# Cross attention with layer norm: another place for the Q projection, and another order and other buffers for the last tiles

**Profiler page.** The page is one execution under the profiler, slowest core; times in us unless marked ns, Lnnn a source line. Parts: engine busy times, 40 slices in busy tenths (PEclk is TensorE's granted clock), DMA queues, the critical chain, the costliest instruction groups (busy, mean ns, idle before and its releaser), DMA issues. The chain is left out here.

```text
span 698.0 us, 13011 instructions
## 1 busy us (share of the span) xinstructions
PE 640.0 (92%) x4096; PEld 497.2 (71%) x4096; DVE 529.6 (76%) x1006; ACT 511.5 (73%) x1562; POOL 490.3 (70%) x641
## 2 busy tenths in 40 slices
PE   7989799999999999999999999999999999987454
PEld 4657487777868686877778686868777786865333
DVE  5667587878888878877889878788779888785444
ACT  4667688778877887887787788878788787774340
POOL 6234457897877777788977787777888786775551
PEclk9989999999999999999999999999999999999776
DMA  8532112222231222212222222222222211112112
GB/s 274 190 96 43 32 61 71 83 91 76 92 101 63 88 78 92 89 64 91 91 87 91 65 88 77 92 92 69 83 92 77 77 61 46 62 46 61 61 45 76
DMA packets 36563, 57.78 MB, mean 83 GB/s; under 512 B 8592, under 2 KB 9616, under 8 KB 36496
## 3 DMA queue, kind: packets, MB, share of 16 engines
q1 hardware_dynamic: 36496, 56.96, 24.7%
HBM read 39.53 MB, written 16.78 MB: 81 GB/s over the span
## 5 line engine op out<-in xcount | busy, mean ns | idle before, releaser
L406 ACT ACTIVATE pr<-pr,nm 128x77 f32<-128x77 f32 x1024 | 269.9, 351 | 53.1 <-DVE nm L526 52.9
L632 POOL TENSOR_TENSOR pn<-pr,rec 128x512 f32<-128x512 f32 x128 | 134.9, 1054 | 100.8 <-DVE rec L535 96.3
L520 DVE SCALAR_TENSOR_TENSOR pr<-msk,bank 128x308 f32<-128x308 uint8 x256 | 109.5, 469 | 66.2 <-PE bank L283 66.2
L328 PE MATMUL bank<-woh,ah 128*128 128x512 f32 x256 | 103.1, 403 | 15.3 <-DVE al L542 15.3
L533 DVE TENSOR_REDUCE sm<-pr 128x8 f32<-128x616 f32 x128 | 99.8, 780 | 19.1 <-ACT pr L406 18.9
L267 PE MATMUL bank<-xh,wqh 128*128 128x512 f32 x256 | 103.9, 406 | 2.2 <-DVE ql L508 1.3
L526 DVE TENSOR_REDUCE nm<-pr 128x8 f32<-128x616 f32 x128 | 101.8, 795 | 4.4
L328 PE MATMUL bank<-woh,al 128*128 128x512 f32 x256 | 102.4, 400 | 0.0
L328 PE MATMUL bank<-wol,ah 128*128 128x512 f32 x256 | 102.2, 399 | 0.0
L267 PE MATMUL bank<-xh,wql 128*128 128x512 f32 x256 | 101.0, 394 | 0.0
L267 PE MATMUL bank<-xl,wqh 128*128 128x512 f32 x256 | 100.2, 391 | 0.0
(11 more groups left out here) (55 smaller groups left out, 1081.2 us busy)
## 6 DMA issues: line engine op xcount, KB each, us to landing
xraw<-xT SPq DMA_DIRECT2D x64, 256.0 KB, 3.0
xres<-x SPq DMA_DIRECT2D x64, 256.0 KB, 2.7
out<-y SPq DMA_DIRECT2D x64, 256.0 KB, 2.0
wk_sb<-wk SPq DMA_DIRECT2D x4, 256.0 KB, 4.1
wq_raw<-wq SPq DMA_DIRECT2D x4, 256.0 KB, 5.8
wv_sb<-wv SPq DMA_DIRECT2D x1, 1024.0 KB, 5.5
wo_raw<-wo SPq DMA_DIRECT2D x1, 1024.0 KB, 6.2
ctx_sb<-ctxT SPq DMA_DIRECT2D x4, 154.0 KB, 3.3
```

The source lines that it names most:

```text
L328: last = nc.tensor.matmul(o[:], w[:, k, r * P:(r + 1) * P], s[:, k, :], start=(n == 0), stop=(n == 3 * KT - 1))
L406: last = nc.scalar.activation(s, s, ACT.Exp, bias=nm[:, t % 2, h:h + 1], scale=1.0)
L520: nc.vector.scalar_tensor_tensor(out=pr[:, 4 * g:4 * g + 4, :], in0=msk[:, b % 2, t % TB, :].unsqueeze(1).broadcast_to([P, 4, LK]), scalar ...
L632: nc.gpsimd.tensor_tensor(pn[:, half, 0:4, :].rearrange("p s (e k) -> p (s e) k", e=2), pr[:, hs, 0:KM], rec[:, t % 2, hs].unsqueeze(2).br ...
```

**Timings so far.**

| what | before |
|---|---|
| time, median of 3 runs | 698.63 us (698.15 to 702.37) |
| the profiled execution: its time, its span | 700.0 us, 698.0 us |
| TensorE (PE) busy | 640.0 us, 92% of the span |
| VectorE (DVE) busy | 529.6 us, 76% |
| ScalarE (ACT) busy | 511.5 us, 73% |
| GpSimd (POOL) busy | 490.3 us, 70% |
| granted clock of TensorE in 240 to 340 us, 670 to 698 us | 1.00, 0.74 |

**Computes.**

```python
# x: (4, 2048, 512)   ctx: (4, 77, 512)   mask: (4, 2048, 77)   16 heads of 32
q = (x @ wq)  split into heads;  k = (ctx @ wk), v = (ctx @ wv) likewise
scores = einsum('bhqd,bhkd->bhqk', q, k) / sqrt(32)
scores = where(mask, -inf, scores)
attn = einsum('bhqk,bhkd->bhqd', softmax(scores), v)
out = attn @ wo + x
return (out - mean(out)) / sqrt(var(out) + 1e-5) * gamma + beta
```

**Patch.** In the main loop `project_q(t + 4)` moves ahead of `weigh_v`: at a tile in SECOND to right behind the first two groups of scores, at a tile in FIRST from behind `transpose_p(t - 1, 1)` to ahead of `weigh_v`. The copies of Q and of the values on ScalarE and VectorE move along. The last four tiles leave the loops and are written out one by one on each engine, with other orders: before, the output projections of tiles 56 to 63 ran one or two to a tile. The last eight outputs get buffers of their own for the statistics, and their y is written over their z or into buffers no longer used (`wv_sb`, `xraw`) in place of the two of y. The last six outputs, not the last four, are finished on VectorE, in two steps of which the first no longer waits for GpSimd's deviation. The diff, without the hunks on the size of the statistics' buffers (8 more slots each), on SyncE's stores (the last eight stand in a loop of their own at the end, each waiting for its y alone) and on GpSimd's `deviation` and `gain_and_shift` (renamed buffers, and no wait for a buffer of another output in the last eight):

```diff
--- before.py
+++ after.py
@@ -27,15 +27,21 @@
 STEP_OF = {(t + r, half): e for e, (t, n, half) in enumerate(STEPS) for r in range(n)}
 E = len(STEPS)
 
-OUTPUTS = {t: (t - 5,) for t in range(5, T - 3)}
-OUTPUTS.update({T - 3: (T - 8, T - 7), T - 2: (T - 6, T - 5), T - 1: (T - 4,), T: (T - 3, T - 2, T - 1)})
-
-FIRST = {t: STEP_OF[t - 4, 0] for t in range(4, T, 4)} | {T - 2: E - 4}
-SECOND = {t: STEP_OF[t - 5, 1] for t in range(5, T, 4)} | {T - 1: E - 3}
-
-
-def outputs(t):
-    return OUTPUTS.get(t, ())
+FIRST = {t: STEP_OF[t - 4, 0] for t in range(4, T - 4, 4)}
+SECOND = {t: STEP_OF[t - 5, 1] for t in range(5, T - 4, 4)}
+LAG = 5
+LAST = T - 8
+VFIN = T - 6
+
+
+def slot(o):
+
+    return o % 2 if o < LAST else 2 + o - LAST
+
+
+def consts(o):
+
+    return 3 * o if o < VFIN else 3 * VFIN + 2 * (o - VFIN)
 
 
 def cross_attention_layernorm(nc, x, xT, ctxT, mask, wq, wk, wv, wo, gamma, beta, out):
...
@@ -108,6 +114,13 @@
         al = sb("al", [P, NG, D], f32r)
         qh, ql = (qh0, qh1), (ql0, ql1)
 
+        def z_of(o):
+
+            return z[:, o % 2] if o < VFIN else wv_sb[:, o - VFIN] if o < VFIN + KT else xraw[:, o - VFIN - KT]
+
+        def y_of(o):
+            return y[:, o % YS] if o < LAST else z_of(o)
+
         bank = [ctx.enter_context(nc.psum_tensor(f"bank{i}", [P, 512], f32)) for i in range(8)]
         SB, PTB, AVB, MB = bank[0:2], bank[2:4], bank[4:6], bank[6:8]
 
...
@@ -134,9 +148,11 @@
             sem(n) for n in ("g_z", "g_vz", "g_id", "g_xl", "g_norm", "g_c", "g_ap", "g_y"))
 
         misc = [("q", i) for i in range(4)]
-        for t in range(T + 2):
-            misc += [("o", o) for o in outputs(t)]
-            misc += [("q", t + 4)] if t + 4 < T else []
+        for t in range(T):
+            o = [("o", t - LAG)] if t >= LAG else []
+            q = [("q", t + 4)] if t + 4 < T else []
+            misc += q + o if t in SECOND else o + q
+        misc += [("o", o) for o in range(T - LAG, T)]
         place = {use: n for n, use in enumerate(misc)}
 
         def misc_bank(use):
...
@@ -332,39 +352,64 @@
 
             for i in range(4):
                 project_q(i)
-            for t in range(T):
+            for t in range(T - 4):
                 scores(t, (0, 1))
                 if t == 0:
                     project_v(0)
                 if t == 1:
                     pe.wait_ge(g_id, 2)
                 if t in SECOND:
+                    project_q(t + 4)
                     weigh_v(SECOND[t])
-                elif outputs(t):
-                    project_o(outputs(t)[0])
+                elif t >= LAG:
+                    project_o(t - LAG)
                 if t >= 1:
                     transpose_p(t - 1, 0)
                 scores(t, (2, 3))
                 if t < 3:
                     project_v(t + 1)
                 if t in SECOND:
-                    if t == 5:
+                    if t == LAG:
                         pe.wait_ge(a_w, KT + 1)
                         pe.wait_ge(v_w, KT + 1)
-                    project_o(outputs(t)[0])
-                for o in outputs(t)[1:]:
-                    project_o(o)
+                    project_o(t - LAG)
+                else:
+                    project_q(t + 4)
                 if t in FIRST:
                     weigh_v(FIRST[t])
+                if t >= 1:
                     transpose_p(t - 1, 1)
-                if t + 4 < T:
-                    project_q(t + 4)
-                if t >= 1 and t not in FIRST:
-                    transpose_p(t - 1, 1)
+
+            scores(T - 4, (0, 1))
+            project_o(T - 9)
+            transpose_p(T - 5, 0)
+            scores(T - 4, (2, 3))
+            weigh_v(E - 6)
+            transpose_p(T - 5, 1)
+            scores(T - 3, (0, 1))
+            transpose_p(T - 4, 0)
+            weigh_v(E - 5)
+            scores(T - 3, (2, 3))
+            transpose_p(T - 4, 1)
+            project_o(T - 8)
+            project_o(T - 7)
+            scores(T - 2, (0, 1))
+            transpose_p(T - 3, 0)
+            scores(T - 2, (2, 3))
+            project_o(T - 6)
+            transpose_p(T - 3, 1)
+            scores(T - 1, (0, 1))
+            weigh_v(E - 4)
+            transpose_p(T - 2, 0)
+            scores(T - 1, (2, 3))
+            project_o(T - 5)
+            weigh_v(E - 3)
+            transpose_p(T - 2, 1)
             transpose_p(T - 1, 0)
-            project_o(T - 3)
+            project_o(T - 4)
             transpose_p(T - 1, 1)
             weigh_v(E - 2)
+            project_o(T - 3)
             weigh_v(E - 1)
             project_o(T - 2)
             project_o(T - 1)
@@ -411,16 +456,16 @@
                 for gi in range(2):
                     act.wait_ge(p_pv, 2 * e + gi + 1)
                     if t >= 4:
-                        act.wait_ge(p_o, t // 4 * 4)
+                        act.wait_ge(p_o, t + n - 4)
                     keep(ah[:, 2 * half + gi, columns(e)], av_bank(e, gi)[:, 0:n * P]).then_inc(a_ah, 1)
 
             def standardise(o):
-                w = o % YS
-                act.wait_ge(g_c, 3 * o + 3)
-                if o >= YS:
-                    act.wait_ge(d_y[w], 16 * (o // YS))
-                nc.scalar.activation(y[:, w], z[:, o % 2], ACT.Identity, bias=rs[:, o % 2, 2:3],
-                                     scale=rs[:, o % 2, 1:2]).then_inc(a_ap, 1)
+                e = slot(o)
+                act.wait_ge(g_c, consts(o) + 3)
+                if YS <= o < LAST:
+                    act.wait_ge(d_y[o % YS], 16 * (o // YS))
+                nc.scalar.activation(y_of(o), z_of(o), ACT.Identity, bias=rs[:, e, 2:3],
+                                     scale=rs[:, e, 1:2]).then_inc(a_ap, 1)
 
             def keep_k(g):
                 act.wait_ge(p_k, g + 1)
@@ -452,28 +497,54 @@
             keep_q(3)
             act.wait_ge(d_wo, 16)
             keep(woh[:], wo_raw[:]).then_inc(a_w, 1)
-            for t in range(T):
-                if 1 <= t < T - 3:
+            for t in range(T - 4):
+                if t >= 1 and t - 1 not in SECOND:
                     keep_q(t + 3)
-                if t >= 2 and t - 1 not in FIRST:
+                if t - 1 in FIRST:
+                    keep_a(FIRST[t - 1])
+                if t >= 2:
                     keep_pt(t - 2, 1)
                 if t + 8 < 4 * NBLK:
                     keep_x(t + 8)
-                for o in outputs(t - 1):
-                    standardise(o)
-                if t in SECOND:
-                    keep_a(SECOND[t])
+                if t > LAG:
+                    standardise(t - LAG - 1)
                 exps(t, 0)
                 if t < 3:
                     keep_v(t)
+                if t in SECOND:
+                    keep_q(t + 4)
+                    keep_a(SECOND[t])
                 if t >= 1:
                     keep_pt(t - 1, 0)
-                if t in FIRST:
-                    keep_a(FIRST[t])
-                    keep_pt(t - 1, 1)
                 if t == 2:
                     keep_v(3)
                 exps(t, 1)
+
+            keep_q(T - 1)
+            keep_pt(T - 6, 1)
+            standardise(T - 10)
+            exps(T - 4, 0)
+            keep_pt(T - 5, 0)
+            exps(T - 4, 1)
+            keep_a(E - 6)
+            keep_pt(T - 5, 1)
+            standardise(T - 9)
+            exps(T - 3, 0)
+            keep_pt(T - 4, 0)
+            keep_a(E - 5)
+            exps(T - 3, 1)
+            keep_pt(T - 4, 1)
+            standardise(T - 8)
+            exps(T - 2, 0)
+            keep_pt(T - 3, 0)
+            exps(T - 2, 1)
+            standardise(T - 7)
+            keep_pt(T - 3, 1)
+            exps(T - 1, 0)
+            keep_a(E - 4)
+            keep_pt(T - 2, 0)
+            exps(T - 1, 1)
+            keep_a(E - 3)
             keep_pt(T - 2, 1)
             keep_pt(T - 1, 0)
             keep_pt(T - 1, 1)
@@ -542,26 +613,28 @@
                     nc.vector.tensor_tensor(al[:, g, cols], av_bank(e, gi)[:, 0:n * P], ah[:, g, cols].bitcast(f32),
                                             ALU.subtract).then_inc(v_al, 1)
 
-            def residual(t):
-                dve.wait_ge(p_o, t + 1)
-                dve.wait_ge(d_xr[t % XR], 16 * (t // XR + 1))
-                if 2 <= t < T - 2:
-                    dve.wait_ge(a_ap, t - 1)
-                nc.vector.tensor_tensor(z[:, t % 2], misc_bank(("o", t))[:], xres[:, t % XR, :],
+            def residual(o):
+                e = slot(o)
+                dve.wait_ge(p_o, o + 1)
+                dve.wait_ge(d_xr[o % XR], 16 * (o // XR + 1))
+                if 2 <= o < VFIN:
+                    dve.wait_ge(a_ap, o - 1)
+                nc.vector.tensor_tensor(z_of(o), misc_bank(("o", o))[:], xres[:, o % XR, :],
                                         ALU.add).then_inc(v_res, 1)
-                dve.wait_ge(v_res, t + 1)
-                nc.vector.bn_stats(st[:, t % 2], z[:, t % 2]).then_inc(v_bs, 1)
-                dve.wait_ge(v_bs, t + 1)
```

(198 more changed lines are left out.)

**Predicted.** The prediction took TensorE to set the pace in the main stretch and a chain through output buffers to bind the last tiles; savings of 9 + 13 + 2 = 24 us gave 674.5 us, range 664 to 686.

**Outcome.** The edit saved 5.6% of the run time.

| | median | ratio to before, 95% interval |
|---|---|---|
| before | 700.5 us (4 runs, 698.15 to 704.49) | |
| the change | 661.56 us (4 runs, 659.65 to 664.75) | 0.9443 [0.9381, 0.9505] |

A forecast was written before the change was run, and what follows sets the result against it.

The forecast's parts named there:

- the three terms: Savings forecast for the main stretch, the last tiles' waits and the last tiles' clock: 9 + 13 + 2 = 24 us.
- The term of the main stretch: Main loop: TensorE's waits at value steps for copied probabilities, 14 us at most, were taken to save 9 us.
- The discount: Main loop: some of the 14 us at most would turn into other waits, so 9 us was taken.
- The term of the holds: Last tiles: own buffers and new order remove stalls on output buffers; of TensorE's 19.7 us of waits, 13 come off.
- The loss in the other direction: Last tiles: softmax chain has no Q work to hide behind; with 3 us more on VectorE, 19.7 us becomes 13.
- The extra work on VectorE: Last tiles: two more outputs finished on VectorE were counted as 3 us against the saving.
- The reason of the holds: Last tiles: ScalarE (7.26, 8.04 us) and VectorE (6.04 us) idle because y was still being written out.
- The term of the clock: Last tiles: 2 us saved of the 3 or so that clock 0.74 costs 11.87 us of matmuls.
- The strongest way to be slower: Main loop: score waits 0.1 us per tile above savings; end: VectorE's chain, no gain; about 705 us; slower by over 1%: 0.02.

**Why the prediction was wrong: right waits, sized too low.**

The forecast was faster, at 674.5 us in a range from 664 to 686; the time is 661.56 us against 700.5, so the direction was right and the size was not: 24 us forecast, 38.9 measured, below the stated range.

**Main cause.** TensorE is the engine that sets the pace, and two kinds of idle time in it were removed. First, in the main loop each pair of value steps (`weigh_v`) held one wait of about a microsecond for the copied probabilities; with a Q projection ahead of each of the two, it is gone. The placement alone took the kernel to 686.25 us against 699.83, and the trace of it reaches tile 60 15.4 us earlier. Second, at the end ScalarE and VectorE stood still for 7.26, 8.04 and 6.04 us because one of the two y buffers was not yet free, with the work that TensorE needed queued behind. Own buffers for seven outputs alone, in the old order, took the kernel to 681.57 us; together with the placement it took 666.23 us, 34.1 of the change's 38.9 us.

**The step that failed is the sizing: each of the three terms was set too low.** In the profiled executions they came to 16.1, 15.9 and 6.25 us, together the 38.3 us between the two spans.

**The term of the main stretch was mis-sized: 9 us forecast, 16.1 measured, of which about 14 are the placement's.** The forecast started from 14 us of waits ahead of the value steps and struck 5 off because "some will turn into other waits". In the main loop none did. Four tiles took 38.59 us before and 37.66 us after, 0.93 us less, and 13 such periods behind the first make 12.1 us. At the first value step TensorE had waited longer, 1.99 us from start to start, and that too is gone: about 1.8 us. The other 2.4 us are not shown to come from the change. Before, that first value step ran at a granted clock of 0.52 (76.0 to 79.4 us):

```profile
75.93 1.96 PE L315 MATMUL bank<-ptr,vm 64*32 64x512 f32 x16 [1.69 <-ACT ptr L375]
```

With own buffers alone, whose main loop is that of before, the same step after the same wait ran at 1.00:

```profile
76.62 1.09 PE L330 MATMUL bank<-ptr,vm 64*32 64x512 f32 x16 [1.69 <-ACT ptr L395]
```

From this step's start to the next Q projection are 4.00 us in the first and 2.41 us in the second, 1.6 us apart. And the tile's scores had begun 0.8 us later in the profile of before (71.99 us) than in that of after (71.22 us).

The discount was not without ground. With the projection moved ahead of the first value step of each pair alone, the wait did turn into another one, of 0.6 us per pair for VectorE's low part of the values, and the gain shrank to 4.6 us (2.9 by the ratio). What kept it away is the second half of the change, the projection ahead of the other value step. That could have been read from the diff: the two value steps share their banks, and it puts 2.8 us of other work between them.

**A recorded wait was smaller than what it cost.** The timeline of before, TensorE alone, around one value step:

```profile
307.31 0.30 PE L283 MATMUL bank<-kl,qh 128*128 128x308 f32 x1
307.45 0.30 PE L283 MATMUL bank<-kh,ql 128*128 128x308 f32 x1
308.61 1.09 PE L315 MATMUL bank<-ptr,vm 64*32 64x512 f32 x16 [0.85 <-ACT ptr L375]
```

The last scores matmul starts 0.14 us behind the one before it, but is drawn 0.30 us long, so the idle time of 0.85 us counts from a drawn end. From start to start the step took 1.16 us where 0.14 was due: 1.02 us lost. The same place after the change, where the value step follows a projection:

```profile
301.23 0.39 PE L287 MATMUL bank<-xl,wqh 128*128 128x512 f32 x1
301.46 0.39 PE L287 MATMUL bank<-xh,wql 128*128 128x512 f32 x1
301.78 1.09 PE L335 MATMUL bank<-ptr,vm 64*32 64x512 f32 x16
```

0.32 us from start to start, against 0.23 between two projections' matmuls: 0.09 us lost. The difference of the two, 0.93 us, is the gain per period of four tiles. The Trainium skill, page "Perfetto Trace Analysis", section "Tensor Engine Instruction (MATMUL, LD_WEIGHTS)", says that the end the profiler gives for a matmul is estimated and not measured. The trace agrees: matmuls drawn 0.39 us long start 0.23 us apart.

**The term of the holds was mis-sized: 13 us forecast, 15.9 measured.** The three long waits of TensorE in the last tiles, 7.80 and 7.54 us for the low parts of the values and 4.39 us for the copied probabilities, 19.7 us together, were read rightly, and so was it that they come from held y buffers. The loss in the other direction, the softmax chain without Q work behind it, was real but smaller than the 6.7 us struck off: with own buffers alone in the old order TensorE's idle time behind the start of tile 60 fell by 13.5 us (32.7 to 19.2), and the whole change brought it to 16.8. The extra work on VectorE is there (51.33 us busy behind tile 60 against 47.47), but it did not keep TensorE from the gain.

**The reason of the holds was told too simply.** The forecast had them as a y "still being written out". Most of the time the store had not even been issued. In the timeline of before, output 56, whose store ended ScalarE's idle time of 8.04 us:

```profile
632.58 0.82 ACT L422 ACTIVATE y<-z,rs 128x512 f32<-128x512 f32 x1
...
653.28 1.29 POOL L658 TENSOR_TENSOR y<-y,gam 128x512 f32<-128x512 f32 x1
654.64 1.26 POOL L660 TENSOR_TENSOR y<-y,bet 128x512 f32<-128x512 f32 x1
655.93 2.90 SPq L228 DMA_DIRECT2D out<-y  x2
```

ScalarE had standardised it at 632.58 us, but GpSimd came to its gain and shift only at 653.28 us, because in its queue the probabilities of tile 62 and the deviations of outputs 58 and 59 stand ahead. Those waited in turn: at 644.61 us GpSimd had been idle 6.09 us for row sums whose exponentials came behind ScalarE's first hold. Of the three holds, 21.3 us, 15.1 had passed when the store was issued (at 638.54, 655.93 and 676.54 us), and only the last 2 us or so of each were the store itself. So a better order can free the two buffers sooner, and more buffers make the delay harmless: with the new order and still two y buffers, ScalarE's holds were gone too.

**The term of the clock was mis-sized: 2 us forecast, 6.25 measured.** It was worked out over the last 28 us alone, where the clock was 0.74. The clock had been low over more of the end: 0.84 in the mean from the start of tile 60, over 54.10 us of busy matmuls. Before the change, after the wait of 7.80 us, the output projection's matmuls started 0.43 us apart, which is the lower of the two levels (1.2 GHz), against 0.23 us at full clock (2.4 GHz):

```profile
662.80 0.63 PE L328 MATMUL bank<-wol,ah 128*128 128x512 f32 x1
663.23 0.63 PE L328 MATMUL bank<-woh,al 128*128 128x512 f32 x1
```

The change took the waits away and the clock came up to 0.96, so an idle microsecond removed at the end was worth more than one. The Trainium skill, page "TensorE: Matmul & The Clock Gate", section "HAM oscillation — how this bites in real kernels", says that long idle gaps between bursts let the clock drop, so that the next burst begins slowly; the trace agrees, with those 0.43 us.

**The strongest way to be slower did not come.** It had TensorE waiting 0.1 us per tile more for scores, because the copies of Q and values came later, and an end that gains nothing, 705 us. After the change TensorE waits ahead of the scores for Q's low part 0.9 us in all, and 0.5 us for a bank of scores to be read.

**What stays open** is the split of the last 4.7 us, from 666.23 us with the placement and own y buffers in the old order to 661.56 us: it can lie in the order of the last tiles, in the two more outputs on VectorE, in the own buffers for z and the statistics or in the earlier first step of the finish. Putting the two outputs back took 665.95 us, which would leave next to nothing for the others; but behind the start of tile 60 the traces give 69.05 us for the old order, 65.80 us with the two outputs put back and 64.64 us for the change, so 3.3 us for the others and 1.2 us for the two outputs.

**What to carry to other kernels.**

Where one engine sets the pace and fills its waits with independent work, look at every pair of steps that share a buffer: moving the filler ahead of the first alone mostly moves the wait to the second (3 to 5 us gained), a filler ahead of each removes it (13.6 us). In the last tiles, look for an engine that stands on a buffer with the queue of others' work behind it, and look who comes ahead of the store: seven buffers taken from tensors no longer used were worth 18.3 us, with no instruction moved. And a discount wants a row that shows what it stands for: of the 5 us struck off in the main loop nothing was there. The undiscounted sum, 14.1 + 19.7 us and 3 us of clock, 36.8 us, is near 38.9 in part by luck, since the waits at the end shrank by less than 19.7 us and the clock gave back more than 3.

**What the runs showed that was not expected.**

Order and buffers largely replace each other. With the Q projection moved in all four kernels, the new order (with own z and statistics) and two y buffers left 71.1 us behind the start of tile 60, the old order with own y buffers 69.0 us, both together 64.6 us, none 88.5 us. And the start of this kernel varies more than its main loop: three kernels with the same program up to tile 59 (the change, and it with two y buffers or with four outputs on VectorE) reached their first value step (`weigh_v`) at 76.16, 76.55 and 78.33 us, and two others (the placement moved, without and with own y buffers) at 77.36 and 80.28 us, while four tiles of the main loop took 37.63 to 37.66 us in all five. A difference of 2 us between single profiles counts only where it arises behind that point.
